# A Mamba, feed-forward, attention and experts kernel: the border between the projection and the selective scan

## The chip, the cores and the metric

The kernel runs on one core of one Trainium2 chip. The metric is the device time of one execution in microseconds, as the median of several runs. One core has five engines that run side by side and meet at semaphores: PE (matmul), VectorE (DVE), ScalarE (ACT), GpSimd (POOL) and SyncE (SP). SP does no arithmetic here; it issues nearly all DMA transfers, in program order, and stands still at each wait in its list.

## The reference

Four blocks follow each other: a Mamba block, a feed-forward layer on the best-scored half of the tokens, attention and a mixture of experts. The change lies in the first. With x the residual stream (2 sequences of 1024 tokens, width 512):

```python
zxbcdt = layernorm(x) @ W_in.T                 # z 1024, x 128, B 128, C 1024, dtl 128
delta  = softplus(dtl @ W_dt.T + b_dt + b_dt)  # 1024 channels
u      = silu(conv4(repeat(x)) + conv_b)       # 1024 channels, causal, along time
# per channel d and state n (16 states):
h[d, n, t] = exp(delta[d, t] * A[d, n]) * h[d, n, t-1] + delta[d, t] * u[d, t] * B[n, t]
y[d, t]    = sum_n h[d, n, t] * C[n, t]
x = x + ((y + u * D) * silu(z)) @ W_out.T
```

## The kernel before, in words

The program is a row of scopes, each with its own buffers and semaphores; between two of them all engines meet in a barrier, GpSimd raises each semaphore of the next scope by one (line 92), and a second barrier lets the scope begin (line 93). Nothing of the next scope is issued before the last wait of the one ahead is over. Intermediate tensors go through memory between scopes.

`project_in` (lines 134 to 459) makes z, B, C, delta, u and du = delta * u for four chunks of 512 tokens. A chunk has 8 tiles of 128 channels. PE projects, ScalarE applies the functions, VectorE does the layer norm, the convolution and the steps of delta on all 8 tiles at once (one instruction over 128 x 4096). The order of the stores is SP's list, written out by hand in `chunk`: B, the three parts of C for each tile, u (line 218), then the 8 tiles of z one by one from two buffers (line 222, each held until ScalarE has made it), then delta (line 224), then du (line 226). At the end SP waits for all of them (lines 229 to 233). VectorE makes delta with its last step at line 452 and du at line 457; `dt_e`, du's buffer, is written again in the next chunk by ScalarE's Abs (line 348), which waits for du's store.

`selective_scan` (lines 462 to 682) works through 16 groups: 8 tiles of channels times 2 sequences. In a group there are 16 states, and for each of them: ScalarE makes the decay (line 582), GpSimd the input, du times a row of B broadcast over the partitions (line 596), VectorE scans 1024 time steps (line 611), PE spreads the row of C over the partitions into PSUM (line 655), VectorE multiplies the state by it (line 635), and PE adds the product up (line 662). Two instructions of VectorE finish a group with u and z (lines 619 and 623), after the second state of the next group. VectorE's order is scan n + 1 ahead of product n. There are 8 buffers for rows of B, loaded 4 and more ahead.

At the start SP issues (lines 550 to 556) seven loads of the first group: delta, du, u, the z gate and the three parts of C, all on one semaphore `g_in[0]` that everybody waits for in full; then four tables, `a_exp`, `ident`, `sel32` and `d_all`, on `consts`; then the first B rows, each on its own semaphore. The seven loads of each later group go out while the group ahead of it is at work, again on one `g_in` of two.

Of the kernel before, what the change touches and what calls it, by code (L numbers as in the profile page):

```python
# [24 lines left out]
Z = 1  # L25
# [82 lines left out]
def cols(ap, start, n):  # L108

    return ap[:, :, bass.ds(start, n)].rearrange("c p t -> p c t")  # L110
# [23 lines left out]
def project_in(nc, a):  # L134
# [9 lines left out]
    with Scope(nc, "proj") as s:  # L144
# [48 lines left out]
        def _(sp):  # L193
# [5 lines left out]
            for n, m in enumerate(((M_DT, M_B + 1), (M_C, M_DT), (M_Z, M_C))):  # L199
                c = slice(m[0] * P, m[1] * P)  # L200
                sp.dma_start(w_in[:, :, c], a["w_in"][:, c].rearrange("(k p) n -> p k n", p=P)).then_inc(w_ok[n], 16)
            def chunk(i, ch, more, more_2):
                g = i * NCH + ch
# [15 lines left out]
                for c in range(NC_T):  # L219

                    s.hold(sp, a_read, Z + g * A_JOBS + J_Z + c + NA + 1)
                    sp.dma_start(a["s_z"][c, :, bass.ds(tok, CH)], z[:, c % 2, :]).then_inc(z_out[c % 2], 16)
                s.hold(sp, delta_ok, Z + g + 1)
                sp.dma_start(cols(a["s_delta"], tok, CH), dt_l[:, :, :]).then_inc(delta_out, 16)
                s.hold(sp, du_ok, Z + g + 1)
                sp.dma_start(cols(a["s_du"], tok, CH), dt_e[:, :, :]).then_inc(du_out, 16)

            over_chunks(sp, chunk)
            for r in range(2):
                sp.wait_ge(c_out[r], Z + B * NCH * NC_T // 2 * 3 * 16)  # L230
                sp.wait_ge(z_out[r], Z + B * NCH * NC_T // 2 * 16)
            for done in (b_out, u_out, delta_out, du_out):
                sp.wait_ge(done, Z + B * NCH * 16)

        @block.gpsimd
# [77 lines left out]
        def _(act):  # L313
# [9 lines left out]
            def chunk(i, ch, more, more_2):  # L323
# [22 lines left out]
                act.wait_ge(a_read, Z + g * A_JOBS + J_XR + NA)  # L346
                act.wait_ge(du_out, Z + g * 16)
                nc.scalar.activation(dt_e[:, :, :], dt_x[:, :, :], ACT.Abs).then_inc(abs_ok, 1)
                for c in range(NC_T):

                    act.wait_ge(v_full, Z + g * V_JOBS + c + 2)
                    act.wait_ge(c_out[c % 2], Z + (g * (NC_T // 2) + c // 2) * 48)
                    nc.scalar.copy(c_hi[:, c % 2, :], ps_v[:, (ch * V_JOBS + c + 1) % NV, :]).then_inc(hi_ok, 1)
                    if c == 1:
                        act.wait_ge(abs_ok, Z + g + 1)
                        nc.scalar.activation(dt_e[:, :, :], dt_e[:, :, :], ACT.Exp, scale=-1.0).then_inc(exp_ok, 1)
                    if c == 4:
                        act.wait_ge(exp_ok, Z + g + 1)
                        act.wait_ge(delta_out, Z + g * 16)
                        act.wait_ge(du_ok, Z + g)  # L360
                        nc.scalar.activation(dt_l[:, :, :], dt_e[:, :, :], ACT.Ln, bias=1.0).then_inc(ln_ok, 1)
# [14 lines left out]
        def _(dve):  # L376
# [26 lines left out]
            def chunk(i, ch, more, more_2):  # L403
# [52 lines left out]
                dve.wait_ge(u_ok, Z + (g + 1) * NC_T)  # L456
                nc.vector.tensor_tensor(dt_e[:, :, :], dt_l[:, :, :], conv[:, :, :], ALU.mult).then_inc(du_ok, 1)

# [3 lines left out]
def selective_scan(nc, a, w_out):  # L462
# [9 lines left out]
    with Scope(nc, "scan") as s:  # L472
# [21 lines left out]
        consts, sel_ok, aexp_ok, cur_ok = (s.sem(n) for n in ("consts", "sel_ok", "aexp_ok", "cur_ok"))  # L494
        g_in = s.sems("g_in", B)
        b_in = s.sems("b_in", NB)
        w_in = s.sem("w_in")
# [18 lines left out]
        def _(sp):  # L516
            def load_group(c, b, i):

# [4 lines left out]
                else:  # L523
                    n = i - 4
                    dst = cs[32 * n:32 * n + 32, b, :, :]
                    src = a["s_c"][n, bass.ds(c, 1), :, part].rearrange("c (q r) t -> (c r) q t", q=N_QUAD)
                sp.dma_start(dst, src).then_inc(g_in[b], 16)

# [9 lines left out]
            def group(c, b, before, after):  # L538
                for n in range(N):
# [7 lines left out]
                    if n in LOAD_AT and after:  # L547
                        load_group(*after, LOAD_AT.index(n))

            for i in range(G_LOADS):  # L550
                load_group(0, 0, i)
            for dst, name in ((a_exp[:, :], "a_log"), (ident[:, :], "c_ident"), (sel32[:, :, :], "c_sel"), (d_all[:, :], "d_param")):
                src = a[name].rearrange("p c n -> p (c n)") if name == "a_log" else a[name]
                sp.dma_start(dst, src).then_inc(consts, 16)
            for n in range(AHEAD):
                load_b(0, 0, n)
            over_groups(sp, group)
            sp.dma_start(w_out[:, :, :], a["w_out"].rearrange("(k p) n -> p k n", p=P)).then_inc(w_in, 16)
# [6 lines left out]
        def _(act):  # L565
# [5 lines left out]
            def group(c, b, before, after):  # L571
# [5 lines left out]
                act.wait_ge(cur_ok, Z + (g + 1) * 2)  # L577
                act.wait_ge(g_in[b], Z + (c + 1) * G_LOADS * 16)
                for n in range(N):
# [7 lines left out]
        def _(pool):  # L587
            nc.gpsimd.nop().then_inc(inp_ok, NB)

            def group(c, b, before, after):  # L590
                s.hold(pool, g_in[b], Z + (c + 1) * G_LOADS * 16)
                for n in range(N):
# [8 lines left out]
        def _(dve):  # L601
# [23 lines left out]
            def group(c, b, before, after):  # L625
                scan((c * B + b) * N, 0)
                for n in range(N):
# [9 lines left out]
                    if n == 1 and before:  # L637
                        finish(*before)

            over_groups(dve, group)  # L640
# [3 lines left out]
        def _(pe):  # L644
# [3 lines left out]

            def spread(c, b, n):

                if n == 0:
                    pe.wait_ge(g_in[b], Z + (c + 1) * G_LOADS * 16)
                pe.wait_ge(hc_ok, Z + (c * B + b) * N + n + NH_)
# [12 lines left out]
            def group(c, b, before, after):  # L666
                g = c * B + b
                if not before:
                    spread(c, b, 0)

# [1890 lines left out]
```

## Time and profile before

| | us |
|---|---|
| three runs | 3056.02, 3050.84, 3052.84; median 3052.84 |
| profiled execution | 3057.79, of it the span of the profile 3056.0 |
| PE busy | 2305.0 (75% of the span) |
| VectorE busy | 1844.6 (60%) |
| ScalarE busy | 999.3 (33%) |
| GpSimd busy | 973.4 (32%) |

The 40 slices of the span show the stages, one digit for the busy tenths of each 76 us:

```profile
PE   7999657676676766767099679699997699169992
DVE  5777779999999999965500053466663511234443
PEclk9999888998998998989599889699998799579996
```

The projection fills slices 1 to 5, the scan slices 6 to 17 with VectorE full, and the stages behind it are mostly PE's. PEclk is the clock that PE was granted, 9 standing for nine tenths of full speed and more. Times in the rows below are microseconds from the start of the span, and durations of single instructions are in microseconds too.

### The profile page before, as it was taken

How to read it: one execution, taken by the hardware profiler on the slowest of the kernel's cores; microseconds unless marked ns; L12 is line 12 of the kernel's file. 1: busy time of each engine (PE TensorE's matmuls, PEld its weight loads, DVE VectorE, ACT ScalarE, POOL GpSimd, SP SyncE). 2: the span in 40 equal slices, each digit the busy share in tenths (PEclk: the TensorE clock that was granted, in tenths of full speed). 3: DMA queues.
4: the chain of work that ended last, by engine and by line, in shares of the span. 5: the costliest groups of instructions: out<-in, count | busy, mean ns of one | idle time of the engine just before them, and what ended most of it. 6: DMA issues, size and time to landing. Idle time of an engine off the chain costs nothing. (4 is left out here: it accounts for less than half of the span.)

```text
span 3056.0 us, 31725 instructions
## 1 busy us (share of the span) xinstructions
PE 2305.0 (75%) x9729; PEld 1354.1 (44%) x9729; DVE 1844.6 (60%) x2341; ACT 999.3 (33%) x1451; POOL 973.4 (32%) x550
## 2 busy tenths in 40 slices
PE   7999657676676766767099679699997699169992
PEld 3444222222222222236066267345554577069991
DVE  5777779999999999965500053466663511234443
ACT  3544332332333333330111021145554211046661
POOL 1111266666666666600300100100000021324335
PEclk9999888998998998989599889699998799579996
DMA  3443476765766765634700244554432511468876
GB/s 142 158 158 144 161 242 197 225 197 196 221 201 179 225 214 166 225 134 154 280 20 21 95 167 165 170 167 158 144 136 101 205 44 41 164 231 282 282 260 249
DMA packets 245271, 528.90 MB, mean 173 GB/s; under 512 B 22724, under 2 KB 77140, under 8 KB 244532
## 3 DMA queue, kind: packets, MB, share of 16 engines
q1 hardware_dynamic: 233028, 486.23, 47.9%
q0 software_dynamic: 12144, 41.43, 3.6%
q8 instruction: 53, 0.87, 0.1%
q14 instruction: 46, 0.38, 0.0%
HBM read 367.75 MB, written 159.57 MB: 173 GB/s over the span
## 5 line engine op out<-in xcount | busy, mean ns | idle before, releaser
L596 POOL TENSOR_TENSOR scan_inp<-scan_du,scan_b_bc 128x1024 f32<-128x1024 f32 x256 | 600.9, 2352 | 365.1 <-DVE scan_h L611 300.8
L611 DVE TENSOR_TENSOR_SCAN scan_h<-scan_decay,scan_inp 128x1024 f32<-128x1024 f32 x256 | 582.0, 2278 | 37.1 <-POOL scan_inp L596 36.7
L662 PE MATMUL scan_ps_y<-scan_hc,scan_ident 128*128 128x512 f32 x1024 | 523.7, 640 | 21.4 <-DVE scan_y L623 21.4
L582 ACT ACTIVATE scan_decay<-scan_delta,scan_a_cur 128x1024 f32<-128x1024 f32 x256 | 286.2, 1118 | 629.9 <-DVE scan_h L611 629.9
L655 PE MATMUL scan_ps_c<-scan_cs,scan_sel 96*128 96x512 bf16 x512 | 162.3, 400 | 300.2 <-DVE scan_hc L635 267.0
L635 DVE TENSOR_TENSOR scan_hc<-scan_h,scan_ps_c 128x1024 f32<-128x1024 f32 x256 | 305.9, 1195 | 36.9 <-PE scan_ps_c L655 36.9
L662 PEld LDWEIGHTS scan_ps_y<-scan_hc,scan_ident 128*128 128x128 f32 x1024 | 209.8, 207 | 224.9 <-issue 156.5
L655 PEld LDWEIGHTS scan_ps_c<-scan_cs,scan_sel 96*128 96x128 bf16 x512 | 33.2, 98 | 495.5 <-DVE scan_hc L635 448.8
L1544 ACT ACTIVATE att_p<-att_ps_s 128x512 f32<-128x512 f32 (+3 forms) x384 | 172.7, 491 | 175.2 <-PE att_ps_s L1465 112.2
L2350 DVE TENSOR_TENSOR moe_wgu_lo<-moe_wgu,moe_wgu_hi 128x1024 fp32r<-128x1024 f32 x62 | 73.2, 1222 | 208.7 <-ACT moe_wgu_hi L2275 208.7
L1571 DVE CUSTOM_DVE_ANT_0 att_junk<-att_ps_a,att_mask 128x128 f32<-128x128 f32 (+3 forms) x256 | 120.3, 486 | 90.6 <-PE att_ps_a L1442 90.1
L1442 PE MATMUL att_ps_a<-att_kT,att_q 96*128 96x512 f32 (+3 forms) x384 | 149.9, 431 | 25.8 <-DMA att_kT<-s_k 21.3
L1462 PE MATMUL att_ps_s<-att_q,att_kT 98*128 98x512 f32 (+3 forms) x384 | 145.0, 400 | 8.0 <-DMA att_q<-att_shift_rows 4.8
L273 PE MATMUL proj_ps_a<-proj_xnT,proj_w_in 128*128 128x512 f32 x320 | 140.7, 599 | 2.9 <-ACT proj_z L371 2.1
L2334 POOL TENSOR_TENSOR moe_wd_lo<-moe_wd,moe_wd_hi 128x1024 fp32r<-128x1024 f32 x31 | 74.4, 2400 | 199.0 <-ACT moe_wd_hi L2296 199.0
L273 PE MATMUL proj_ps_v<-proj_xnT,proj_w_in 128*128 128x512 f32 x288 | 129.2, 598 | 9.6 <-DVE proj_c_res L432 9.6
L1046 DVE TENSOR_TENSOR ffn_y<-ffn_ps_y,ffn_b 128x512 f32<-128x512 f32 x8 | 5.5, 692 | 199.2 <-PE ffn_ps_y L1013 199.2
L1569 DVE TENSOR_REDUCE att_top<-att_ps_a 128x1 f32<-128x512 f32 x128 | 88.0, 687 | 39.7 <-PE att_ps_a L1442 38.6
L1013 PE MATMUL ffn_ps_y<-ffn_w,ffn_hT 128*128 128x512 f32 x256 | 110.4, 593 | 1.6 <-ACT ffn_hT L1031 1.6
L1462 PEld LDWEIGHTS att_ps_s<-att_q,att_kT 98*128 98x128 f32 x384 | 74.8, 197 | 77.2 <-issue 63.1
L244 POOL CAST proj_c_mid<-proj_c_res 128x512 bf16<-128x512 f32 x32 | 21.7, 678 | 267.6 <-DVE proj_c_res L432 267.6
L1442 PEld LDWEIGHTS att_ps_a<-att_kT,att_q 96*128 96x128 f32 x384 | 78.6, 211 | 57.1 <-issue 17.5
(300 smaller groups left out, 4519.3 us busy)
## 6 DMA issues: line engine op xcount, KB each, us to landing
scan_b_bc<-s_b SPq DMA_DIRECT2D x256, 512.0 KB, 11.0
s_xs<-att_zeros POOLq DMA_DIRECT2D x31, 512.0 KB, 7.1
moe_xs<-s_xs SPq DMA_DIRECT2D x31, 512.0 KB, 5.4
moe_wgu<-in_wg SPq DMA_DIRECT2D x31, 512.0 KB, 3.9
moe_wgu<-in_wu SPq DMA_DIRECT2D x31, 512.0 KB, 4.8
moe_wd<-in_wd SPq DMA_DIRECT2D x31, 512.0 KB, 4.8
s_ys<-moe_y SPq DMA_DIRECT2D x31, 512.0 KB, 5.2
scan_cs<-s_c SPq DMA_DIRECT2D x48, 256.0 KB, 15.9
```

What stands on the lines that cost most here:

```text
L273: last = nc.tensor.matmul(dst, w_in[:, k, m * P:(m + 1) * P], xnT[:, ch, k, :], start=(k == 0), stop=(k == KD - 1))
L582: nc.scalar.activation(decay[:, n % RD, :], delta[:, b, :], ACT.Exp, scale=a_cur[:, b, n:n + 1]).then_inc(exp_ok, 1)
L596: nc.gpsimd.tensor_tensor(inp[:, n % R, :], du[:, b, :], b_bc[:, k, :], ALU.mult).then_inc(inp_ok, 1)
L611: nc.vector.tensor_tensor_scan(h[:, n % NH_, :], decay[:, n % RD, :], inp[:, n % R, :], 0.0, ALU.mult, ALU.add).then_inc(scan_ok, 1)
L635: nc.vector.tensor_tensor(hc[:, n % R, :], h[:, n % NH_, :], ps_c[:, :], ALU.mult).then_inc(hc_ok, 1)
L655: last = nc.tensor.matmul(ps_c[:, half * 512:half * 512 + 512], sel[:, n % 4, :], cs[:, b, n // 4, half * 512:half * 512 + 512], start=Tru ...
L662: last = nc.tensor.matmul(ps_y[:, half * 512:half * 512 + 512], ident[:, :], hc[:, n % R, half * 512:half * 512 + 512], start=(n == 0), st ...
L1013: last = nc.tensor.matmul(ps_y[:, t % NV, :], hT[:, f, t * P:(t + 1) * P], w2[:, f, :], start=(f == 0), stop=(f == KF - 1))
L1442: nc.tensor.matmul(ps_a[:, bank(g, ring(j)), 0:n], q[0:K_ROWS, n_buf, h, t * P:(t + 1) * P].bitcast(F32R), kT[0:K_ROWS, n_buf, h, k:k + n] ...
L1462: last = nc.tensor.matmul(ps_s[:, k % NS, lo:hi], kT[:, b, h, kb * P:(kb + 1) * P].bitcast(F32R), q[:, b, h, half * CH + lo:half * CH + hi ...
L1544: nc.scalar.activation(p[:, step % 2, h, lo:hi], ps_s[:, k % NS, lo:hi], ACT.Exp, scale=SCALE).then_inc(exp_ok, 1)
L1571: nc.vector.tensor_tensor_reduce(junk[:, j % NA, 0:n], src, mask[:, CH - n:CH], 1.0, -HIGH, ALU.add, ALU.max, dst).then_inc(top_ok, 1)
```

## The change

Three things are edited. In the projection, the last chunk's delta is stored between the sixth and the seventh tile of z; in the other chunks it stays behind z. du is computed in two halves of four tiles and stored in two halves, so its store semaphore counts 32 per chunk. In the scan, the four tables are loaded first, then the first group's delta, du, B row 0, the three parts of C, B rows 1 to 3, u and the z gate; the first group has semaphores of its own (`first_delta`, `first_du`, `first_c`, `first_u_z`), and each engine waits only for what it reads.

```diff
+            def put_delta(g, tok):
+                s.hold(sp, delta_ok, Z + g + 1)
+                sp.dma_start(cols(a["s_delta"], tok, CH), dt_l[:, :, :]).then_inc(delta_out, 16)
...
                 for c in range(NC_T):
+                    if c == NC_T - 2 and not more:
+                        put_delta(g, tok)
                     s.hold(sp, a_read, Z + g * A_JOBS + J_Z + c + NA + 1)
                     sp.dma_start(a["s_z"][c, :, bass.ds(tok, CH)], z[:, c % 2, :]).then_inc(z_out[c % 2], 16)
-                s.hold(sp, delta_ok, Z + g + 1)
-                sp.dma_start(cols(a["s_delta"], tok, CH), dt_l[:, :, :]).then_inc(delta_out, 16)
-                s.hold(sp, du_ok, Z + g + 1)
-                sp.dma_start(cols(a["s_du"], tok, CH), dt_e[:, :, :]).then_inc(du_out, 16)
+                if more:
+                    put_delta(g, tok)
+                for half in range(2):
+                    k = slice(half * NC_T // 2, (half + 1) * NC_T // 2)
+                    s.hold(sp, du_ok, Z + 2 * g + half + 1)
+                    sp.dma_start(cols(a["s_du"][k, :, :], tok, CH), dt_e[:, k, :]).then_inc(du_out, 16)
...
-                nc.vector.tensor_tensor(dt_e[:, :, :], dt_l[:, :, :], conv[:, :, :], ALU.mult).then_inc(du_ok, 1)
+                for half in range(2):
+                    k = slice(half * NC_T // 2, (half + 1) * NC_T // 2)
+                    nc.vector.tensor_tensor(dt_e[:, k, :], dt_l[:, k, :], conv[:, k, :], ALU.mult).then_inc(du_ok, 1)
...
-            for i in range(G_LOADS):
-                load_group(0, 0, i)
             for dst, name in ((a_exp[:, :], "a_log"), (ident[:, :], "c_ident"), (sel32[:, :, :], "c_sel"), (d_all[:, :], "d_param")):
                 src = a[name].rearrange("p c n -> p (c n)") if name == "a_log" else a[name]
                 sp.dma_start(dst, src).then_inc(consts, 16)
-            for n in range(AHEAD):
+            load_group(0, 0, 0, first_delta)
+            load_group(0, 0, 1, first_du)
+            load_b(0, 0, 0)
+            for i in range(3):
+                load_group(0, 0, 4 + i, first_c)
+            for n in range(1, AHEAD):
                 load_b(0, 0, n)
+            load_group(0, 0, 2, first_u_z)
+            load_group(0, 0, 3, first_u_z)
...
-                act.wait_ge(g_in[b], Z + (c + 1) * G_LOADS * 16)
+                if before:
+                    act.wait_ge(g_in[b], Z + (c + b) * G_LOADS * 16)
+                else:
+                    act.wait_ge(first_delta, Z + 16)
...
+                    if n == N // 2 and not before:
+                        dve.wait_ge(first_u_z, Z + 2 * 16)
```

GpSimd waits for `first_du` and PE for `first_c` in the same way, and the counts on `du_out` and `du_ok` elsewhere are doubled to fit.

## Rows read from the trace of the kernel before

**Rows 1.** Waits, 335 to 400: who waited for whom, us, times, longest.
```profile
POOL scan_inp L596 <- DMA scan_b_bc<-s_b: 52.0, 1, 52.0
DVE scan_h L611 <- POOL scan_inp L596: 36.7, 1, 36.7
```

**Rows 2.** Waits of the SP queue, 360 to 378.
```profile
SPq L233 <- DMA s_delta<-proj_dt_l: 5.1, 1, 5.1
SPq L233 <- DMA s_du<-proj_dt_e: 5.1, 1, 5.1
SPq L93 <- PEq L93: 2.9, 1, 2.9
```

**Rows 3.** Timelines, first scan steps: start, duration, engine, line, what, [idle before].
```profile
393.46 0.31 ACT L567 ACTIVATE scan_a_exp<-scan_a_exp 128x128 f32<-128x128 f32 x1 [14.34 <-DMA scan_d_all<-in_d_param]
...
394.57 2.34 POOL L596 TENSOR_TENSOR scan_inp<-scan_du,scan_b_bc 128x1024 f32<-128x1024 f32 x1 [51.96 <-DMA scan_b_bc<-s_b]
...
397.01 2.29 DVE L611 TENSOR_TENSOR_SCAN scan_h<-scan_decay,scan_inp 128x1024 f32<-128x1024 f32 x1 [36.74 <-POOL scan_inp L596]
399.67 2.29 DVE L611 TENSOR_TENSOR_SCAN scan_h<-scan_decay,scan_inp 128x1024 f32<-128x1024 f32 x1 [0.37 <-issue]
...
402.98 2.28 DVE L611 TENSOR_TENSOR_SCAN scan_h<-scan_decay,scan_inp 128x1024 f32<-128x1024 f32 x1
```

**Rows 4.** Waits over the whole scan, 396 to 1325.
```profile
DVE scan_hc L635 <- PE scan_ps_c L655: 36.9, 32, 1.7
```

**Rows 5.** Timeline of the SP queue at the border (issues).
```profile
356.07 0.33 SPq L222 DMA_DIRECT2D s_z<-proj_z  x1
...
361.90 0.33 SPq L222 DMA_DIRECT2D s_z<-proj_z  x1
362.34 0.38 SPq L224 DMA_DIRECT2D s_delta<-proj_dt_l  x1
362.83 0.66 SPq L226 DMA_DIRECT2D s_du<-proj_dt_e  x1
377.83 0.35 SPq L527 DMA_DIRECT2D scan_delta<-s_delta  x1
```

**Rows 6.** DMA issues, 360 to 380: KB each, median us to landing.
```profile
s_delta<-proj_dt_l SPq DMA_DIRECT2D x1, 2048.0 KB, 6.9
s_du<-proj_dt_e SPq DMA_DIRECT2D x1, 2048.0 KB, 11.5
```

**Rows 7.** Timeline of VectorE, last instruction of the projection.
```profile
355.85 4.42 DVE L457 TENSOR_TENSOR proj_dt_e<-proj_dt_l,proj_conv 128x4096 f32<-128x4096 f32 x1
```

**Rows 8.** Waits of the SP queue, 1920 to 1936, start of the attention.
```profile
SPq L93 <- PEq L93: 4.0, 1, 4.0
```

**Rows 9.** Timeline of the SP queue, loads of the scan's first group.
```profile
378.24 0.43 SPq L527 DMA_DIRECT2D scan_du<-s_du  x1
...
379.18 0.43 SPq L527 DMA_DIRECT2D scan_sz<-s_z  x1
...
384.54 0.53 SPq L532 DMA_DIRECT2D scan_b_bc<-s_b  x1
...
387.63 0.37 SPq L532 DMA_DIRECT2D scan_b_bc<-s_b  x1
```

**Rows 10.** DMA issues, stretches around the four issues of rows 9.
```profile
scan_du<-s_du SPq DMA_DIRECT2D x1, 512.0 KB, 5.9
...
scan_sz<-s_z SPq DMA_DIRECT2D x1, 512.0 KB, 8.3
...
scan_b_bc<-s_b SPq DMA_DIRECT2D x1, 512.0 KB, 11.0
...
scan_b_bc<-s_b SPq DMA_DIRECT2D x1, 512.0 KB, 19.3
```

**Rows 11.** Windows: stretch, length, busy of five engines, PEclk, DMA share, GB/s.
```profile
404.00:406.00 2.00, 0.16 (x1) 0.00 (x0) 2.00 (x2) 0.70 (x1) 2.00 (x1) 0.50 0.71 219
406.00:408.00 2.00, 1.56 (x3) 0.80 (x4) 2.00 (x2) 0.42 (x1) 2.00 (x2) 0.50 1.03 401
```

**Rows 12.** Windows: 8 us in the stage of the shared expert.
```profile
2462.00:2470.00 8.00, 8.00 (x29) 6.40 (x28) 1.38 (x2) 0.00 (x0) 0.00 (x0) 0.76 0.00 0
```

More of the change, by code:

```diff
@@ L231, in _ @@
                 sp.wait_ge(z_out[r], Z + B * NCH * NC_T // 2 * 16)
-            for done in (b_out, u_out, delta_out, du_out):
+            for done in (b_out, u_out, delta_out):
                 sp.wait_ge(done, Z + B * NCH * 16)
+            sp.wait_ge(du_out, Z + B * NCH * 32)
         @block.gpsimd
@@ L346, in chunk @@
                 act.wait_ge(a_read, Z + g * A_JOBS + J_XR + NA)
-                act.wait_ge(du_out, Z + g * 16)
+                act.wait_ge(du_out, Z + g * 32)
                 nc.scalar.activation(dt_e[:, :, :], dt_x[:, :, :], ACT.Abs).then_inc(abs_ok, 1)
@@ L359, in chunk @@
                         act.wait_ge(delta_out, Z + g * 16)
-                        act.wait_ge(du_ok, Z + g)
+                        act.wait_ge(du_ok, Z + 2 * g)
                         nc.scalar.activation(dt_l[:, :, :], dt_e[:, :, :], ACT.Ln, bias=1.0).then_inc(ln_ok, 1)
@@ L495, in selective_scan @@
         g_in = s.sems("g_in", B)
+        first_delta, first_du, first_c, first_u_z = (s.sem(n) for n in ("first_delta", "first_du", "first_c", "first_u_z"))
         b_in = s.sems("b_in", NB)
@@ L516, in _, with load_group @@
         def _(sp):
-            def load_group(c, b, i):
+            def load_group(c, b, i, done):
                 part = slice(b * L, (b + 1) * L)
@@ L526, in load_group @@
                     src = a["s_c"][n, bass.ds(c, 1), :, part].rearrange("c (q r) t -> (c r) q t", q=N_QUAD)
-                sp.dma_start(dst, src).then_inc(g_in[b], 16)
+                sp.dma_start(dst, src).then_inc(done, 16)
             def load_b(c, b, n):
@@ L547, in group @@
                     if n in LOAD_AT and after:
-                        load_group(*after, LOAD_AT.index(n))
-            for i in range(G_LOADS):
-                load_group(0, 0, i)
+                        load_group(*after, LOAD_AT.index(n), g_in[after[1]])
             for dst, name in ((a_exp[:, :], "a_log"), (ident[:, :], "c_ident"), (sel32[:, :, :], "c_sel"), (d_all[:, :], "d_param")):
@@ L590, in group @@
             def group(c, b, before, after):
-                s.hold(pool, g_in[b], Z + (c + 1) * G_LOADS * 16)
+                if before:
+                    s.hold(pool, g_in[b], Z + (c + b) * G_LOADS * 16)
+                else:
+                    s.hold(pool, first_du, Z + 16)
                 for n in range(N):
@@ L647, in _, with spread @@
             pe.wait_ge(sel_ok, Z + 1)
-            def spread(c, b, n):
-                if n == 0:
-                    pe.wait_ge(g_in[b], Z + (c + 1) * G_LOADS * 16)
+            def spread(c, b, n, first=False):
+                if n == 0 and first:
+                    pe.wait_ge(first_c, Z + 3 * 16)
+                elif n == 0:
+                    pe.wait_ge(g_in[b], Z + (c + b) * G_LOADS * 16)
                 pe.wait_ge(hc_ok, Z + (c * B + b) * N + n + NH_)
@@ L668, in group @@
                 if not before:
-                    spread(c, b, 0)
+                    spread(c, b, 0, True)
                 for n in range(N):
```

## The prediction

> **What bounds the kernel now.** I read first the list of waits around the border between projection and scan, then the waits of the SP queue there, then the engine timelines of the scan's first microseconds, last the landings of the transfers. In the first the reader sees GpSimd idle for 52.0 us until the first broadcast row of B has landed, and VectorE 36.7 us until GpSimd's first product is done [rows 1]. SP's own list splits the border: 5.1 us for the last delta to land, 5.1 us more for du, which was issued right behind it, and 2.9 us in the barrier of the scope's start [rows 2]. From then on the scan runs on VectorE: the second scan instruction starts at 399.67 us, the third at 402.98, a step of 3.31 us, while one product on GpSimd takes 2.34; ScalarE had waited 14.34 us for the last of the scan's four small tables, until 393.46 [rows 3]. VectorE's only repeated idle time in all 16 groups is 36.9 us in 32 pieces, at PE [rows 4]. So a microsecond taken off before the second scan is a microsecond off the kernel, as long as every later B row lands before its turn; nothing else of the change lies on that path.
>
> **The border: delta ahead of z.** In the last chunk SP issues z 5 at 356.07, z 7 at 361.90, delta at 362.34 and du at 362.83; the scan's first load goes out at 377.83 [rows 5]. Delta takes 6.9 us to land and du 11.5 [rows 6], so delta lands at 369.24 and du at 374.33: 2048 KB need 5.09 us when the engines are already busy, and a z tile of 256 KB an eighth of that, 0.64. VectorE starts du at 355.85, so delta is complete then, just ahead of z 5's issue, and du is complete at 360.27 [rows 7]. After the change SP issues delta behind z 5, at about 356.5, and it lands at about 356.5 + 6.9 = 363.4. z 6 and z 7 queue behind it, 0.64 each, and du last: 363.4 + 0.64 + 0.64 + 5.09 = 369.8. Before it was 374.33: 4.5 us gained. The bounds: du cannot be issued before 362.34, behind z 7, and alone would need delta's 6.9 us, so it lands at 369.2 at the earliest (5.1 gained); if z 6 and z 7 each cost twice their share, 3.2. Nobody waits for z 6 or z 7 but SP's end: ScalarE has no z tile after z 7, and the slot of z 7 is freed by z 5, which is issued ahead of delta. What is late next is du's transfer itself, behind SP's wait for z 7.
>
> **du in halves.** Two instructions of half the size in place of one of 4.42 us [rows 7]. The first half is ready 2.2 us sooner, but in the last chunk SP stands at z 7 until 361.9, when both halves are long done (360.3 plus one more start, at most 0.1 us): no gain and no loss. In the three other chunks the same extra 0.1 us is on VectorE while du's storing is not waited for until a later chunk's Abs; I take nothing, bounds 0 and 0.3 us. One more DMA issue per chunk on SP, 0.5 us, is hidden in the last chunk by the queue, which still has delta to move. The Trainium skill ("DMA: Bandwidth & Descriptors", section "Anatomy of one DMA") gives each DMA a fixed 2.0 us beside its bytes; if the two halves paid it one after the other, the border would gain 2.0 us less, but two transfers issued 0.5 us apart here land 5.1 us apart for their bytes alone, so the sum goes without it.
>
> **Four more semaphores.** Ahead of a scope's barrier GpSimd raises every semaphore by one. SP waits there 2.9 us for the scan's 26 [rows 2] and 4.0 us for the attention's 38 [rows 8]: (4.0 - 2.9) / 12 = 0.09 us each. Four more cost 0.4 us on the path; bounds 0 and 0.6. The scan's first issue moves from 377.83 to 377.83 - 4.5 + 0.4 = 373.7.
>
> **The order of the scan's loads.** Times from here count from the first issue, t0 (377.83 before). SP issues du at 0.41, the z gate at 1.35, B row 1 at 6.71, B row 7 at 9.80 [rows 9]; they land 5.9, 8.3, 11.0 and 19.3 us later [rows 10], at 6.3, 9.65, 17.7 and 29.1. The landings follow the order of issue, and the engines are full all the while, so a load moved back gives its time to what stands ahead. Between du and B row 1 there now stand u and z; their landings account for 9.65 - 6.3 = 3.3 us. After the change they stand behind B rows 1 to 3. Ahead of B row 1 there are then the same four tables, delta, du, B row 0 and the three parts of C: 17.7 - 3.3 = 14.4 us. The tables now stand first and the big loads are issued some four times 0.5 us later; while only small transfers are in flight the engines may be idle for a part of this. I add 0.3 us (bounds 0 and 1.5): row 1 lands at 14.7.
> What starts on it: before, GpSimd began with row 0 at 16.74, and its second product, right behind the first, let the second scan start at 21.84 [rows 3]. After, row 0 lands before C and row 1, at about 14.7 less one broadcast row (1.3 us) less C (up to 4 us), near 9.5; the first product is done near 12 and the second starts at row 1's landing. From the start of a product to the start of its scan are 397.01 - 394.57 = 2.44 us, with 0.2 us from landing to start: second scan at 14.7 + 0.2 + 2.44 = 17.3. Gain 21.84 - 17.3 = 4.5 us; bounds 3.3 (the 1.5 us of idle queue) and 4.8.
> The other waits have cover. The last table lands at 15.6 now, 9.9 us after its issue behind a full queue. It is issued at 1.6 after the change; if it took 9.9 us again, it would land at 11.5, and with 1.0 us of preparation and 1.1 us a decay the second decay would be done at 14.7, ahead of the second scan. PE needs all of C, near 13.4, and its spread must be there when the second scan ends, at 19.6. u and z are needed by the finish after the second group's first steps, near 80; their new wait stands at the ninth step, near 40. In all other groups the waits change only their counts.
>
> **Rivals.**
> *The B rows become the wait.* Row 7 landed at 29.1 after t0, and the bytes ahead of it are the same as before, so it lands there again; it is needed at 17.3 - 2.4 + 6 x 3.31 = 34.8. Rows 4 and 5 are tighter: row 4, moved behind u and z, is needed at 24.8 and lands at 29.1 less three rows, which is 25.2 at 1.3 us a row (512 KB at 401 GB/s) and earlier if those three are slower. In one stretch there the queue moved 219 GB/s instead of the 401 just behind it [rows 11]; if such a spell falls ahead of row 4, VectorE stands for about 2 us. Then 6.6 us are left: 3046.2.
> *The new order gives nothing.* If the engines served all outstanding loads side by side, row 1 would land with the same bytes in flight, and only the border would count: 8.6 - 4.5 = 4.1 us, 3048.7. The landings in order speak against it. The Trainium skill (same page, "Queues, rings and completion order") says that completion is not first in, first out for one issuing engine; that rule is this rival's, and the rows show it in no large load here.
> *Slower.* The place is PE in the stages behind the scan. PE falls to the lower of its clock levels (1.2 GHz, 0.50) after an idle gap and rises again only later; in one stretch of the shared expert's stage the granted clock was 0.76 over 8 us in which PE was busy throughout [rows 12], 1.9 us lost. A start 8.6 us earlier can move where these dips fall. To end 0.2% slower it has to cost 8.6 + 6.1 = 14.7 us, some eight such stretches; at exactly that the time would be 3058.9. For it: the three runs of one kernel differ by 5.2 us. Against: that whole spread is a third of what it needs. The same mechanism in small gives the forecast a few microseconds either way.
>
> **Chances.** My forecast 0.73, B rows 0.11, new order gives nothing 0.10, slower 0.03, clock dips that move the time by more than 5 us without that 0.03. My forecast's own range is 3040.5 to 3048; it takes in the bounds (border 3.2 to 5.1, semaphores 0.6 to 0, loads 3.3 to 4.8: gains of 5.9 to 9.9) and 2 us of the median's own scatter. With the two small-gain rivals: 3039.5 to 3049.5. Faster by over 0.2% means below 3046.7: nine tenths of the first case, half of the second, a fifth of the third, half of the last: 0.66 + 0.06 + 0.02 + 0.02 = 0.76. Slower: the slower rival and a third of the last case, 0.04. Within 0.2%: the rest, 0.20.
>
> **What would show it.** Delta's landing near 363, du's near 369.8, the scan's first issue near 373.7, SP's barrier wait 3.3 us. B row 1 landing 14.7 us after that issue, GpSimd with a gap of 2 to 3 us between its first two products, the second scan near 391, and from there VectorE in steps of 3.31 us with no wait on GpSimd. The scan's end, and all after it, 8.6 us sooner. Wrong it would be if du still landed after 372, if row 1 landed later than 17 after t0, or if VectorE waited for GpSimd again at the fourth to sixth scan.

## The result, and the profile after

The changed kernel took 3046.01 us, the median of nine runs (3040.87 to 3053.91), against 3055.8 for the kernel before in nine runs (3047.3 to 3057.89). The two medians lie 9.8 us apart. The ratio of the two, estimated with its scatter, is 0.9973 with a 95% interval of 0.9963 to 0.9984, which makes the change 8.3 us faster, between 4.9 and 11.3. The prediction was 8.6 us and 3044.2. A later set of runs of the same pair gave 0.9961 (0.9948 to 0.9974). The profiled execution took 3046.64 us with a span of 3044.6, 11.4 shorter than the span before; that larger difference is partly chance, as the runs below show.

The border, in the waits of the SP queue (us, times, longest) from 360 to 377 and in its timeline (start, duration, engine, line, what). These answer to [rows 2] and [rows 5]:

```profile
SPq L242 <- DMA s_du<-proj_dt_e: 4.6, 1, 4.6
...
SPq L93 <- PEq L93: 3.2, 1, 3.2
...
SPq L241 <- DMA s_z<-proj_z: 1.7, 1, 1.7
...
358.84 0.33 SPq L228 DMA_DIRECT2D s_z<-proj_z  x1
...
359.28 0.40 SPq L204 DMA_DIRECT2D s_delta<-proj_dt_l  x1
...
365.11 1.02 SPq L234 DMA_DIRECT2D s_du<-proj_dt_e  x2
376.46 0.35 SPq L564 DMA_DIRECT2D scan_a_exp<-in_a_log  x1
```

Of the two waits of 5.1 us for delta and du, delta's is gone; 1.7 us for the last z tile stand ahead of du's 4.6. All of this profile's projection is 2.7 us later than before, from a cause ahead of the change (below), so stretches are compared and not clock readings. ScalarE's last z starts at 363.98; from there to the scan's first issue are 12.48 us, where the kernel before had 377.83 - 361.21 = 16.62.

The landings (KB, us from issue), for delta, the two halves of du, the last table, then du, B row 0 and B row 1 in the scan, answering to [rows 6] and [rows 10]:

```profile
s_delta<-proj_dt_l SPq DMA_DIRECT2D x1, 2048.0 KB, 6.9
...
s_du<-proj_dt_e SPq DMA_DIRECT2D x1, 1024.0 KB, 5.1
...
s_du<-proj_dt_e SPq DMA_DIRECT2D x1, 1024.0 KB, 7.1
...
scan_d_all<-in_d_param SPq DMA_DIRECT2D x1, 4.0 KB, 2.6
...
scan_du<-s_du SPq DMA_DIRECT2D x1, 512.0 KB, 6.1
...
scan_b_bc<-s_b SPq DMA_DIRECT2D x1, 512.0 KB, 8.2
...
scan_b_bc<-s_b SPq DMA_DIRECT2D x1, 512.0 KB, 9.8
```

And the scan's first steps on GpSimd and VectorE, answering to [rows 3]:

```profile
387.70 2.34 POOL L619 TENSOR_TENSOR scan_inp<-scan_du,scan_b_bc 128x1024 f32<-128x1024 f32 x1 [42.34 <-DMA scan_b_bc<-s_b]
392.22 2.34 POOL L619 TENSOR_TENSOR scan_inp<-scan_du,scan_b_bc 128x1024 f32<-128x1024 f32 x1 [2.19 <-DMA scan_b_bc<-s_b]
...
390.13 2.29 DVE L634 TENSOR_TENSOR_SCAN scan_h<-scan_decay,scan_inp 128x1024 f32<-128x1024 f32 x1 [27.05 <-POOL scan_inp L619]
394.65 2.29 DVE L634 TENSOR_TENSOR_SCAN scan_h<-scan_decay,scan_inp 128x1024 f32<-128x1024 f32 x1 [2.23 <-POOL scan_inp L619]
396.86 1.20 DVE L658 TENSOR_TENSOR scan_hc<-scan_h,scan_ps_c 128x1024 f32<-128x1024 f32 x1
397.97 2.28 DVE L634 TENSOR_TENSOR_SCAN scan_h<-scan_decay,scan_inp 128x1024 f32<-128x1024 f32 x1
...
408.71 1.22 DVE L658 TENSOR_TENSOR scan_hc<-scan_h,scan_ps_c 128x1024 f32<-128x1024 f32 x1 [1.84 <-PE scan_ps_c L682]
```

The reader sees GpSimd's gap of 2.19 us between its first two products: B row 1 now stands behind C, and the second scan waits for it. From the first issue to the second scan are 18.19 us (21.84 before), to the third 21.51 (25.15 before). After that VectorE never waits for GpSimd again. The last row shows PE holding VectorE for 1.84 us, where the kernel before lost 1.32 at the same place. Later profiles put the start in a spread: row 1 of B lands 14.5 to 15.6 us after the first issue in the six kernels with this list of loads, and the third scan starts 20.8 to 21.7 us after it in the five of them that also keep the waits.

### The profile page after: what moved, and what is told of

It reads as the page before. It is cut to its first block and busy times, and to the rows that moved or that the text cites. A ratio compares the mean times of both kernels' runs of the same rounds, so it can differ in the third digit from the quotient of the medians.

```text
span 3044.6 us, 31742 instructions
## 1 busy us (share of the span) xinstructions
PE 2302.2 (76%) x9729; PEld 1349.9 (44%) x9729; DVE 1845.0 (61%) x2345; ACT 999.8 (33%) x1451; POOL 974.0 (32%) x550
## 5 line engine op out<-in xcount | busy, mean ns | idle before, releaser
L689 PE MATMUL scan_ps_y<-scan_hc,scan_ident 128*128 128x512 f32 x1024 | 524.7, 641 | 21.4 <-DVE scan_y L646 21.4
L1469 PE MATMUL att_ps_a<-att_kT,att_q 96*128 96x512 f32 (+3 forms) x384 | 149.9, 431 | 25.9 <-DMA att_kT<-s_k 21.4
L253 POOL CAST proj_c_mid<-proj_c_res 128x512 bf16<-128x512 f32 x32 | 21.8, 680 | 270.3 <-DVE proj_c_res L441 270.3
L1469 PEld LDWEIGHTS att_ps_a<-att_kT,att_q 96*128 96x128 f32 x384 | 78.5, 211 | 57.2 <-issue 17.4
## 6 DMA issues: line engine op xcount, KB each, us to landing
scan_b_bc<-s_b SPq DMA_DIRECT2D x256, 512.0 KB, 11.3
```

The costliest lines, as they stand in the source:

```text
L689: last = nc.tensor.matmul(ps_y[:, half * 512:half * 512 + 512], ident[:, :], hc[:, n % R, half * 512:half * 512 + 512], start=(n == 0), st ...
L1469: nc.tensor.matmul(ps_a[:, bank(g, ring(j)), 0:n], q[0:K_ROWS, n_buf, h, t * P:(t + 1) * P].bitcast(F32R), kT[0:K_ROWS, n_buf, h, k:k + n] ...
```

## The experiments

The table splits each profile into stretches, in us: from ScalarE's last z tile to the scan's first issue; from there to the third scan; from there to the last finish of the scan. The fourth column is VectorE's first wait of over 0.1 us for PE that is common to all (ahead of the fourth product with the state), the fifth the shared expert's stage, from its first cast to the first cast of the experts. All are differences of starts in the timelines.

| kernel | last z to first issue | to third scan | to scan's end | first PE wait | shared expert |
|---|---|---|---|---|---|
| before | 16.62 | 25.15 | 922.96 | 1.32 | 280.06 |
| e4_before_again | 16.62 | 24.79 | 923.62 | 1.64 | 274.77 |
| e1_border | 12.20 | 23.90 | 921.79 | 0.73 | 273.71 |
| e5_old_order | 12.54 | 24.11 | 921.29 | 0.49 | 274.90 |
| e2_order | 16.94 | 20.91 | 922.57 | 1.11 | 274.35 |
| after | 12.48 | 21.51 | 923.99 | 1.84 | 273.64 |
| e12_after_again | 12.52 | 21.62 | 923.77 | 1.71 | 274.31 |
| e3_du_whole | 12.49 | 21.69 | 923.56 | 1.61 | 274.03 |
| e8_sems12 | 13.45 | 20.75 | 923.74 | 1.70 | 274.09 |
| e6_one_wait | 12.52 | 28.51 | 923.49 | 1.58 | 274.08 |
| e7_b1_first | 12.54 | 20.02 | 921.29 | 0.48 | 274.64 |
| e9_tables_act | 12.51 | 20.52 | 921.63 | 0.65 | 274.02 |
| e10_best_scan | 12.56 | 18.39 | 923.72 | 1.68 | 277.36 |
| e11_best_both | 11.11 | 19.10 | 921.30 | 0.49 | 281.19 |

### e1_border and e2_order: each half alone

The first is the changed `project_in` with the old `selective_scan`, the second the reverse; nothing else is edited.

> Only the projection's edits (delta ahead of the last two z tiles, du in halves); the scan starts as in the kernel before. Theory: from ScalarE's last z to the scan's first issue 16.62 us before, 12.48 after; here 12.1 (after's, less 0.4 us for four semaphores that are not there), and 21.8 us from the first issue to the second scan. Time about 4.5 us under the kernel before. Rival (the border gains nothing by itself, the new order of loads did all): 16.6 us and no gain.

> Only the scan's edits (tables and first loads in the new order, own semaphores); the projection as in the kernel before. Theory: last z to first issue 17.0 us (16.62 plus 0.4 for four semaphores), first issue to second scan 18.2 us instead of 21.84; time 3 to 3.5 us under the kernel before. If the two halves of the change were not independent (the loads fast only because of what was stored late, or the reverse) it would be over 20 us.

Measured: e1_border 3049.8 us, ratio 0.9987 (0.9978 to 0.9997), that is 4.0 us; e2_order 3050.69, ratio 0.9992 (0.9979 to 1.0005), 2.4 us. The stretches are sharper than the times: 12.20 us at the border in the one, 16.94 in the other, and 20.91 to the third scan in the other. So each half shortens its own stretch without the other. In e1_border the second scan was not at 21.8 but about 20.6. Its first product started 15.85 us after the first issue (16.74 and 16.38 in the two profiles of the kernel before), and its first two scans stand back to back,

```profile
389.41 20.80 POOL L607 TENSOR_TENSOR scan_inp<-scan_du,scan_b_bc 128x1024 f32<-128x1024 f32 x9 [46.66 <-DMA scan_b_bc<-s_b]
...
391.85 4.58 DVE L622 TENSOR_TENSOR_SCAN scan_h<-scan_decay,scan_inp 128x1024 f32<-128x1024 f32 x2 [31.37 <-POOL scan_inp L607]
```

(GpSimd and VectorE timelines of e1_border). The list of loads is the same in all three, so 0.5 to 0.9 us is how far the same start moves from run to run.

The halves do not add up as far as the scan's end, however. From the last z tile to the last finish of the scan (the first three columns added) the kernel before took 964.7 and 965.0 us, e2_order 960.4, e1_border 957.9, and the changed kernel 958.0. The border alone gained as much on this path as the whole change: in e1_border the scan behind the third step was shorter (921.79 against 923.99 us in the changed kernel), and that gave back what the new order of loads had saved. e5_old_order below, again the new border with the old list, took 957.9 too. The last section shows where the scan's length comes from. The timed runs speak for more from the order of loads, 8.3 and 11.9 us with it against 4.0 (0.9 to 6.7) without, but they come from different sets, e1_border's profiled execution was the fastest of its ten (3039.81 against a median of 3049.8), and e2_order's own interval takes in 1. How much of the order's gain reaches the end of the kernel is not shown.

### e3_du_whole: du in one piece

```diff
-                for half in range(2):
-                    k = slice(half * NC_T // 2, (half + 1) * NC_T // 2)
-                    s.hold(sp, du_ok, Z + 2 * g + half + 1)
-                    sp.dma_start(cols(a["s_du"][k, :, :], tok, CH), dt_e[:, k, :]).then_inc(du_out, 16)
+                s.hold(sp, du_ok, Z + g + 1)
+                sp.dma_start(cols(a["s_du"], tok, CH), dt_e[:, :, :]).then_inc(du_out, 16)
```

with the instruction on VectorE and the counts to match.

> The changed kernel with du again in one instruction and one store. Theory: SP stands at the last z tile when both halves are done, so halving is worth nothing in the last chunk: last z to first issue 12.4 to 12.6 us, as with halves (12.48). Rival (halves let the store start sooner, or pay a second fixed cost at its end): over 0.5 us away from 12.48, longer by the first, shorter by the second.

Measured: 12.49 us, to 0.01 what the halves give. SP's timeline in e3_du_whole, the last z and then du in one issue:

```profile
361.97 0.33 SPq L228 DMA_DIRECT2D s_z<-proj_z  x1
362.41 0.39 SPq L232 DMA_DIRECT2D s_du<-proj_dt_e  x1
373.77 0.34 SPq L560 DMA_DIRECT2D scan_a_exp<-in_a_log  x1
```

Halving du is worth nothing at this border, in either direction. The border's whole gain is delta's.

### e4_before_again: the kernel before, once more

> The kernel before, unchanged, profiled once more. The two profiles differ by 11.4 us, of which 5.0 are there at the second scan, 2.7 were lost to the kernel before ahead of anything that the change touches (in the first 26 us), and some 6 came in the shared expert's stage. Theory: these two are the clock's, not the change's: a second profile of the same kernel moves by one to six microseconds at the same two places. Rival (the change moves them): they stay as in the first profile within 0.5 us.

Measured: its shared expert's stage took 274.77 us, not 280.06, and the changed kernel's took 273.64. The windows over that stage (length, busy of five engines, PEclk, DMA share, GB/s), first the two profiles of the kernel before, then after:

```profile
2416.00:2696.00 280.00, 172.57 (x774) 141.42 (x772) 62.50 (x126) 38.34 (x63) 71.79 (x64) 0.78 0.25 91
```
```profile
2416.00:2691.00 275.00, 166.30 (x773) 136.53 (x772) 62.29 (x126) 38.37 (x64) 71.78 (x64) 0.80 0.26 93
```
```profile
2412.00:2686.00 274.00, 166.08 (x772) 136.45 (x772) 62.04 (x125) 38.70 (x64) 71.85 (x64) 0.80 0.26 94
```

The same matmuls, some 773, kept PE busy for 172.57, 166.30 and 166.08 us, with a lower mean granted clock in the first. So some 5 to 6 us of the 11.4 between the first two profiles are PE's clock and not the change. e10 and e11 had longer stages again (277.36 and 281.19), with nothing edited there.

The theory failed in its other half: the start of the projection did not move in this run. The first copy out of PE's bank stands at 23.45 us, and at 23.40 in the first profile. It moved among later kernels, though: 26.1 us in the changed kernel, 23.5 and 23.4 in e3_du_whole and e12_after_again, 25.9 in e8_sems12. PE's lines for the projection's first matmuls, from 19 to 27 us, before and after, show what differs:

```profile
L273 PE MATMUL proj_ps_a<-proj_xnT,proj_w_in 128*128 128x512 f32 x16 | 7.1, 599 | 0.8 <-DVE proj_xnT L396 0.8
```
```profile
L282 PE MATMUL proj_ps_a<-proj_xnT,proj_w_in 128*128 128x512 f32 x11 | 7.3, 832 | 0.8 <-DVE proj_xnT L405 0.8
```

The same matmul took 599 ns on average in the one and 832 in the other. As e12_after_again is the changed kernel itself and has the short ones, the 2.7 us are a draw of the run.

### e5_old_order and e6_one_wait: the order or the waits

e5_old_order keeps the new semaphores and puts the loads back into the old list; e6_one_wait keeps the new order and lets two engines wait for everything:

```diff
                     act.wait_ge(first_delta, Z + 16)
+                    act.wait_ge(first_du, Z + 16)
+                    act.wait_ge(first_c, Z + 3 * 16)
+                    act.wait_ge(first_u_z, Z + 2 * 16)
```

and the same for GpSimd.

> The changed kernel with the scan's loads in the old order (seven group loads, tables, B rows), but with the semaphores of their own kept. Theory: the order alone gives the scan's gain, since B row 0 lands last of all that the first step needs; from the scan's first issue to the third scan 24 to 25.2 us, as in the kernel before (25.15 and 24.8 in its two profiles), against 21.5 after the change. Rival (the finer waits give the gain): near 21.5.

> The changed kernel with the new order of loads, but ScalarE and GpSimd wait for all seven loads of the first group before they start (PE for C alone, as changed). Theory: order and finer waits only work together. The z gate lands 20.7 us after the first issue, so GpSimd starts at 20.9, the first scan at 23.3 and the third near 29: 7.5 us later than after the change and 4 later than before it. Rival (order alone is enough, the first loads would all be there anyway): near 21.5.

Measured: 24.11 us to the third scan in e5_old_order, 28.51 in e6_one_wait. Both are as the theory had it. GpSimd's first product in e5_old_order starts 389.92 - 373.87 = 16.05 us after the first issue, still at B row 0; and in e6_one_wait the list of waits names the z gate:

```profile
POOL scan_inp L625 <- DMA scan_sz<-s_z: 51.6, 1, 51.6
```

Neither part does it alone. Finer waits with the old order save nothing (24.11 us, against 23.90 in e1_border without them), as the row needed first is last in the list; the new order with a common wait costs 7 us more than both together and about 3.5 more than the kernel before.

### e7_b1_first: B row 1 ahead of C

```diff
             load_b(0, 0, 0)
+            load_b(0, 0, 1)
             for i in range(3):
                 load_group(0, 0, 4 + i, first_c)
-            for n in range(1, AHEAD):
+            for n in range(2, AHEAD):
```

> The changed kernel with B row 1 loaded ahead of the three parts of C instead of behind them. Theory (the second product's row is what the scan's start waits for now): row 1 lands near 12.3 us after the first issue, GpSimd has no gap, and the third scan starts near 19.7 instead of 21.5. Rival (C, needed by PE before the first product with the state, becomes the wait at once, or the loads share the engines side by side): 21 or later, with VectorE waiting for PE at its first product with the state.

Measured: 20.02 us, 1.5 less than after the change and 0.7 less than the lowest of the five profiles with the changed start. GpSimd's second product starts 12.4 us after the first issue instead of 15.76. VectorE's timeline of e7_b1_first:

```profile
390.49 2.29 DVE L635 TENSOR_TENSOR_SCAN scan_h<-scan_decay,scan_inp 128x1024 f32<-128x1024 f32 x1 [0.52 <-POOL scan_inp L620]
393.22 1.22 DVE L659 TENSOR_TENSOR scan_hc<-scan_h,scan_ps_c 128x1024 f32<-128x1024 f32 x1 [0.44 <-PE scan_ps_c L683]
395.66 2.29 DVE L635 TENSOR_TENSOR_SCAN scan_h<-scan_decay,scan_inp 128x1024 f32<-128x1024 f32 x1 [1.22 <-POOL scan_inp L620]
```

Row 1 had been the wait, as the theory said. But half of what it gave back went to the next two in the list, 0.44 us for C (the rival's place, at a small price) and 1.22 us for row 2.

### e8_sems12: what a semaphore costs

```diff
         b_in = s.sems("b_in", NB)
+        s.sems("idle", 12)
```

> The changed kernel with twelve more semaphores in the scan's scope that nobody uses. Theory: 0.09 us each ahead of the scope's barrier, so 13.6 us from ScalarE's last z to the scan's first issue instead of 12.48, and the rest as it is. Rival (the 0.4 us booked for the change's four semaphores is no cost of theirs): 12.5.

Measured: 13.45 us, 0.95 more for twelve, 0.08 each. The rest was not quite as it was: the third scan came at 20.75 us instead of 21.5, with the same loads, which is the spread named above. SP's barrier wait of e8_sems12:

```profile
SPq L93 <- PEq L93: 4.2, 1, 4.2
```

With 26, 30 and 42 semaphores in the scope it is 2.9, 3.2 and 4.2 us.

### e9_tables_act: the tables on ScalarE's queue

```diff
-                sp.dma_start(dst, src).then_inc(consts, 16)
+                act.dma_start(dst, src).then_inc(consts, 16)
```

for the four tables, issued from ScalarE's own list.

> The changed kernel with its four small tables issued by ScalarE instead of SP, so that delta is SP's first issue. It measures the idle time that the tables ahead of the big loads cost, which I had put at 0.3 us of at most 1.5. Theory (bytes bound, the issue time is mostly hidden): row 1 of B lands within 0.5 us of where it did (15.5 us after the scan's first issue) and the third scan starts at 21.0 to 21.5. Rival (all four issue times show): 19.6.

Measured: 20.52 us, and GpSimd's second product at 388.67 - 373.90 = 14.8 us after the first issue, 1.0 earlier than after the change. But that is no clear gain. Row 1 landed at 14.5 us, and in the six kernels with the tables in front it landed at 14.5, 14.7, 15.0, 15.3, 15.5 and 15.6: on average the tables cost 0.6 us, and no single pair of profiles can tell this from the 0.3 that had been booked. The rival's 19.6 did not come. And the move was not free, for the tables no longer land first. ScalarE's and VectorE's waits of e9_tables_act:

```profile
DVE scan_h L634 <- ACT scan_decay L602: 26.1, 1, 26.1
...
ACT scan_a_exp L584 <- DMA scan_d_all<-in_d_param: 6.9, 1, 6.9
```

The first scan waits for ScalarE's decay now, since the tables share the engines with the big loads of the other queue: ScalarE could begin only 10.5 us after the first issue, against 3.96 after the change.

### e10_best_scan and e11_best_both: towards a faster start

```diff
             load_b(0, 0, 0)
+            load_b(0, 0, 1)
             for i in range(3):
-                load_group(0, 0, 4 + i, first_c)
-            for n in range(1, AHEAD):
+                load_c(i, slice(0, 1), first_c)
+            for n in range(2, AHEAD):
                 load_b(0, 0, n)
-            load_group(0, 0, 2, first_u_z)
-            load_group(0, 0, 3, first_u_z)
+            for i in range(3):
+                load_c(i, slice(1, N_QUAD), rest_c)
```

with the tables on ScalarE's queue, u and the z gate behind B row 7, and PE's wait for `rest_c` ahead of state 4. e11_best_both adds, in the last chunk:

```diff
-                    if c == NC_T - 2 and not more:
-                        put_delta(g, tok)
+                    if not more and c in (NC_T - 4, NC_T - 2):
+                        put_half(a["s_delta"], tok, dt_l, delta_ok, delta_out, g, (c - NC_T + 4) // 2)
+                    if not more and c == NC_T - 1:
+                        for half in range(2):
+                            put_half(a["s_du"], tok, dt_e, du_ok, du_out, g, half)
...
```

Here `put_half` stores one half of four tiles, and VectorE makes delta with its last step in two halves as well.

> The changed kernel with four more edits at the scan's start: tables issued by ScalarE, B row 1 ahead of C, only the first quarter of C (the states 0 to 3) ahead of rows 2 and 3 and the rest behind them, u and the z gate behind row 7. Theory (what lands ahead of rows 1 and 2 sets the start): 0.56 MB of C leave the front, so rows 1 and 2 land near 10.5 and 13 us, and the third scan starts near 17.5 instead of 21.5; GpSimd's four first products, 2.35 us each, are then the wait. Rival (first delta, du and row 0 set it): over 19.5.

> The kernel of e10_best_scan with one more step at the border: delta's last instruction in halves, its first half stored ahead of the last four z tiles, its second ahead of the last two, both halves of du ahead of the last z. Theory (the stores are limited by bytes from the moment delta's store starts): last z to the scan's first issue near 10.0 us instead of 12.48, and the third scan near 17.5 after that; 6.5 us under the changed kernel, 15 under the kernel before. Rival (earlier stores hold up the z tiles that ScalarE waits for, and PE behind it): the last z starts later by what the border gains, no better than e10.

> The changed kernel itself, on the same chip as e11, for comparison and for the clock's share. Theory: 12.5 us from last z to first issue and third scan at 21.5 plus or minus 0.7, as in its first profile, whatever the start of the projection and the shared expert's stage do; about 8 us under the kernel before. Rival (its first profile was a lucky one): either stretch over 1 us off.

Measured: the third scan at 18.39 us in e10_best_scan, 3.1 earlier than after the change and 0.9 short of the theory. The four products on GpSimd do stand without a gap from 9.05 us on; the wait is ScalarE again, whose tables landed 10.7 us after the first issue:

```profile
389.45 4.47 DVE L643 TENSOR_TENSOR_SCAN scan_h<-scan_decay,scan_inp 128x1024 f32<-128x1024 f32 x2 [26.34 <-ACT scan_decay L611]
```

e11_best_both has 11.11 us at the border, 1.4 less than after the change and not the 2.5 expected. Its rival did not come, for the last z tile started only 0.25 us later than in e12_after_again, as the whole projection did. But that tile's store now stands last, behind du, and landed 6.4 us after its issue, at 368.7, 7.1 us after the tile's start where du's last byte had come 8.7 us after it. Its third scan came at 19.10 us, 1.6 later than the theory had it, again behind ScalarE's decay. Its path from the last z to the scan's end is 951.5 us against 957.9 in e12_after_again, 6.4 less. In the timed runs it took 3041.8 us, ratio 0.9953 (0.9939 to 0.9967), and e12_after_again 3043.19, ratio 0.9961 (0.9948 to 0.9974). Both beat the kernel before; the intervals overlap, so that e11 beats the changed kernel is not shown by its times. Of the 6.4 us, 2.5 are the PE waits that show in the table's third column, taken here as chance, and its profile lost 7 us in the shared expert's stage, which no edit touched. e12_after_again repeated the changed kernel's two stretches to 0.04 and 0.11 us.

## Why the prediction came out right, and which steps missed

**Delta ahead of z.** Right in mechanism and size. Delta was issued 0.44 us behind z 5 and landed 6.9 us later; the last byte of du landed 372.7 - 363.98 = 8.7 us after the start of the last z, where the prediction's 369.8 - 361.21 gives 8.6. Before it was 13.1. e1_border shows it alone.

**Du in halves, nothing.** Right: 12.48 and 12.49 us. The Trainium skill ("DMA: Bandwidth & Descriptors", section "Anatomy of one DMA") gives a DMA on GpSimd's path a fixed cost of about 2.0 us. On SP's queue here no such cost is paid a second time: the two halves, issued 0.5 us apart, landed within 7.6 us of the first issue, and du in one piece within 7.6 us of its own.

**Semaphores, 0.4 us.** Measured 0.08 each, so 0.3 for the four (e8_sems12); SP's barrier wait rose from 2.9 to 3.2 as said.

**The order of loads, 4.5 us.** The mechanism was right: VectorE's second scan starts as soon as row 1 has landed and been used, GpSimd shows the gap foreseen (2.19 us), and rows 4 to 7 never stop it, so the rival of the B rows did not come. The order rival fell with e2_order and e5_old_order: with the old list row 1 landed 16.9 to 17.8 us after the first issue in four profiles, with the new one at most 15.6. That all landings follow the order of issue is not quite so: in the kernel before, the third part of C (256 KB) was issued 0.7 us ahead of the first table and landed 0.8 us behind it. The size of the term was too large. The second scan came at 18.19 us instead of 17.3, and between 17.4 and 18.4 in the five profiles with this start, because row 1 landed at 15.5 us (14.5 to 15.6) and not at 14.7. Row 0 landed at 11.0 us, not near 9.5: it took 2.6 us behind du, twice a row's share at the full rate; as only row 1 mattered, this cost nothing by itself. And the old start, which the prediction took from one profile as 21.84 us to the second scan, was 20.6 to 21.8 in four. To the third scan the four profiles of the old list average 24.5 us and the five of the changed start 21.3: a gain of 3.2 us, just under the lower of the bounds I had set (3.3). Behind the new border alone it is 24.0 against 21.4.

**ScalarE's tables.** I allowed them 9.9 us as a worst case. At the head of an empty queue the last took 2.6 us to land. With the big loads of the other queue beside them they are there only some 9 to 10 us after the last one's issue, and then they hold the first scan (e9, e10, e11).

**The steady scan is untouched.** This is where the prediction failed: it booked every microsecond ahead of the second scan as a microsecond off the kernel, and took the scan behind it as fixed, which it is not. From the third scan to the scan's end the fourteen profiles spread from 921.3 to 924.0 us, in step with the first PE wait (0.48 to 1.84 us). The kernel before had drawn 922.96, the changed one 923.99, so about 1 us of the gain on the path was given back in those two profiles. From the last z to the scan's end the kernel before took 964.7 and 965.0 us, the changed kernel 958.0 and 957.9: 6.9 us, where I had summed 8.6.

**The total.** That 8.6 us lies so near the measured 8.3 is in part luck. The terms of the sum came to 4.4 - 0.3 + 3.2 us, and part of the last was lost again in the scan; the interval of the timed runs, 4.9 to 11.3 us, takes in 6.9 as well as 8.6. The predicted time, 3044.2 against 3046.01, leans on a median of three runs, 3052.84, where nine runs gave 3055.8.

**The clock rival** was right in its mechanism and too small to turn the sign: PE's clock moved single executions by up to 7 us in one stage, and it did so in the kernel before as well (280.06 and 274.77 us).

## What to carry to other kernels

At a border between two stages, list what the first step of the next stage needs, engine by engine, then load in that order and let each engine wait for its own loads: e5 and e6 show that the one without the other gains nothing or loses. A store that is ready early should stand ahead of the small ones that trickle behind it, as a full queue costs only its bytes, and time in which it stands idle does not come back. When each such wait is removed, the one behind it in the list takes over at once (row 1, then C and row 2, then ScalarE's tables), so a gain of several microseconds shrinks by half at the next. Below some 5 us, compare stretches of the timeline rather than times, since the times scatter by more; but repeat the profile, and follow the stretch to the end of the stage, as a shorter start can be given back behind it.

## What the hardware showed that I had not expected

The scan's length follows the clock that PE has when the scan starts. VectorE's wait for PE in the first group took values from 0.48 to 1.84 us, with the same instructions ahead of it. In all fourteen profiles PE's granted clock is at the lower of its two levels (0.50, 1.2 GHz) when the scan begins, and goes up to the upper one (1.00, 2.4 GHz) once, 1.6 to 3.0 us before this wait ends. The later it goes up, the longer the wait. The windows over the 3 us ahead of that product (length, busy of five engines, PEclk, DMA share, GB/s), first after, where the wait was 1.84 us, then e5_old_order, where it was 0.49:

```profile
405.71:408.71 3.00, 3.00 (x8) 1.39 (x7) 1.16 (x2) 1.12 (x1) 3.00 (x3) 0.78 1.02 416
```
```profile
404.37:407.37 3.00, 3.00 (x9) 1.33 (x8) 2.51 (x2) 0.81 (x2) 3.00 (x2) 1.00 1.03 419
```

The other profiles keep the same order: 0.80 for waits of 1.71, 1.70 and 1.68 us, 0.81 for 1.64 and 1.61, 0.82 for 1.58, 0.86 for 1.32, 0.90 for 1.11, 0.96 for 0.73, 0.98 for 0.65, and 1.00 for the other two at 0.48 and 0.49. From there the wait moved group by group towards the same 1.67 us: 0.49, 0.91, 1.29, 1.49, 1.58, 1.63, 1.66 in e5_old_order, and 1.84, 1.58, 1.63, 1.66, 1.67 in the changed kernel. So a low first wait is worth up to 2.7 us over the whole scan. In the scan's steady part the clock is 0.91 on average.

The five kernels with the changed start (after, e2, e3, e8, e12) drew first waits of 1.11 to 1.84 us and scans of 923.5 us on average, the four with the old list 0.49 to 1.64 and 922.4. Behind the new border the contrast is larger: the clock went up 30.5 and 30.8 us after the scan's first issue with the old list (e5, e1) and 29.7 to 30.6 us with the new one (after, e12, e3, e8), although the third scan starts 2.6 us sooner with the new one. There the time saved at the start was spent at the lower clock. Whether the new order itself makes this more likely stays open: it would give back 1.1 us on average, and nine draws do not settle it. e7, e9, e10 and e11 start sooner still and drew 0.48, 0.65, 1.68 and 0.49 us, and what sets the moment at which the clock goes up no run here separates.

A small transfer on a second queue does not keep its own pace beside a full one. The 4 KB table that lands 2.6 us after its issue at the head of an empty queue was awaited for 9.1 us on ScalarE's queue, while SP's had loads of 512 KB under way (issued at 375.27, ScalarE's wait over at 384.40, in e9_tables_act).
